# A decoder layer on eight cores: a new order for the first loads, merges and norms

## The chip, the cores and the metric

The kernel runs on the 8 cores of one Trainium2 chip. Each pair of cores takes one of four batches, and each core of a pair writes one half of the output columns. The cores exchange nothing while they run. The time is device microseconds of the slowest core, as a median over several runs.

## The reference, cut to what matters

The layer takes x (4 x 1024 x 512, float32) and does three things, each added to x:

```python
def _layernorm(x):  return (x - mean(x)) / sqrt(var(x) + 1e-5)

x = x + self_attention(_layernorm(x), Wq, bq, Wk, bk, Wv, bv)      # causal, one head of width 512
x = x + cross_attention(_layernorm(x), ctx_1024, ...)              # 16 heads, a key is seen by heads of its own class of 4
x = x + ffn(_layernorm(x), ...)                                    # base product + the best of 8 experts' adapter
# inside self_attention:
Q = x @ Wq.T + bq ; K = x @ Wk.T + bk ; V = x @ Wv.T + bv
Z = softmax(causal(Q @ K.T / sqrt(512))) @ V
```

Only the opening of the first part is touched by the change: loading, the first layer norm, the product of Wq and Wk, the queries and the values.

## The kernel before, in words

Every matrix product is done to nearly float32 accuracy by three passes in the reduced type fp32r. An operand is split in a rounded part (HI, a copy that rounds) and a rest (LO, the operand minus its HI), and HI.HI, HI.LO and LO.HI are summed (`product`, L342). So each operand costs one rounding, on ScalarE, and one rest, on VectorE.

Queries and keys are never formed apart. The weights are merged once into a matrix (Wq times Wk): `merge(k)` (L357) adds the share of the k-th 128 rows, 12 matmuls of 128x128 by 128x512 into the four upper PSUM banks, and there are KC = 4 of them. Ahead of each, `m_round(k)` (L935, ScalarE) makes two roundings, and `m_rest(k)` (L1158, VectorE) two rests. The scores are then z times merged times z transposed, with z the normalised x.

x is cut into TT = 8 tiles of 128 rows. For tile n: `ln_stats(n)` (L1124, VectorE: two instructions), `ln_rstd(n)` (L812, GpSimd: two small instructions), `ln_apply(n)` (L1137, VectorE: z), `transpose_z(n)` (L349, TensorE: four transposes into one PSUM bank), `z_hi(n)` (L917, ScalarE) and `z_lo(n)` (L1142, VectorE), which also hands the bank back. z, the statistics and the reciprocal deviation have two buffers each (index n % 2).

After that come, on TensorE: the bias row and its transposes (`bias_row`, `bias_columns`, L369 and L379), four `q_units` of 12 matmuls each for the first 512 rows (L406), which need the four merged banks and z tiles 0 to 3, then `class_all(0)` (L399: keys and values of the cross attention's first class, 24 matmuls 256 wide and two transposes) and `value_units` (L417: eight units of 12 matmuls, one for each tile). Every unit takes one of the PSUM banks 0 to 3 in strict rotation (`Units.take`, L66), and waits until VectorE has left that bank. For `q_units(0, (c,))` the bank is left by L1186, after ScalarE's L968. `rest_of_quarters` (L1169) makes the rests of the class's data in four instructions of 128x512, and `weights_rest` (L1148) the rests of the value weights in one of 128x2048.

The order of the work on each engine is written out by hand, one queue for each engine: TensorE from L595, SyncE (all loads) from L748, GpSimd from L863, ScalarE from L1026, VectorE from L1334. On each engine instructions run strictly in that order, and semaphores tie the engines together. GpSimd, once it has the eight `ln_rstd`, runs eight `add_bias` (L824), which add a bias row to the eight tiles of x, until about 45 us. TensorE starts with WARMING = 12 products of ones that nobody reads (L596; each shows as two matmuls), then waits for two small constants (the identity matrix and `smalls`, L598), and begins to merge.

Of the kernel before, what the change touches and what calls it, by code (L numbers as in the profile page):

```python
# [109 lines left out]
def decoder_layer(nc, t):  # L110
# [5 lines left out]
    with ctx:  # L116
# [40 lines left out]
        smalls = sb("smalls", KC + 3 * STRIDE + E + E * KC + 1)  # L157
        stats = sb("stats", 2, 6)
        mv = sb("mv", 2, 2)
        rstd = sb("rstd", 2, 2)  # L160
        shift = sb("shift", 2, 1)
        half = sb("half", 1)
# [41 lines left out]
        probs = view(r_p, 0, 2, S, dt=FP32)  # L204
        pT = view(r_pt, 0, 2, 2, TT, P)

        k_st = view(r_keys, 0, STRIDE, GH, KEYS)
# [46 lines left out]

        consts = sem("consts")
# [4 lines left out]
        m_hi, m_lo = sem("m_hi"), sem("m_lo")  # L260
        cls_in = [sem(f"cls_in{r}") for r in range(STRIDE)]
# [42 lines left out]

        NCONST = 2
        WARMING = 12
        QUARTERS = 4
# [30 lines left out]


        @block.tensor  # L340
        def _(pe):
# [7 lines left out]
            def transpose_z(n):  # L349
                out = units.take(pe, "z", n, split=True)  # L350
                pe.wait_ge(z_done, n + 1)
                for c in range(KC):
                    last = nc.tensor.transpose(out[:, c * P:(c + 1) * P], z[:, n % 2, c * P:(c + 1) * P], ident[:, :])  # L353
                last.then_inc(units.s_full("z", n), 1)


            def merge(k):  # L357
                pe.wait_ge(m_lo, 2 * (k + 1))
                for c in range(KC):
                    if k == 0:  # L360
                        units.take(pe, "merged", c, split=True, banks=4 + c)
                    out = units.view("merged", c)
                    for n, (a, r) in enumerate(PARTS):
                        last = nc.tensor.matmul(out, m_hl[:, a, k, 0, c * P:(c + 1) * P], m_hl[:, r, k, 1, :],  # L364
                                                start=(k == 0 and n == 0), stop=(k == KC - 1 and n == len(PARTS) - 1))
                    if k == KC - 1:
                        last.then_inc(units.s_full("merged", c), 1)
# [48 lines left out]

            def value_units():  # L417
                pe.wait_ge(wv_lo, 1)
                for i in range(QT, TT):
                    units.left(pe, "z", i)  # L420
                for i in range(TT):
# [288 lines left out]
        def _(sp):  # L710
# [41 lines left out]
            load_m(1)  # L752
            load_x(1)
            load_m(2)
            load_x(2)
            load_m(3)
            load_x(3)
            load_x(4)
            load_x(5)
            sp.dma_start(wv_raw[:, LO, :, :], t["s_wvT"]).then_inc(wv_in, 16)  # L760
            load_x(6)
            load_x(7)
            load_class(0)
# [47 lines left out]
        def _(pool):  # L811
            def ln_rstd(n):  # L812
                pool.wait_ge(mv_done, n + 1)
                nc.gpsimd.tensor_scalar(rstd[:, n % 2, 0:1], mv[:, n % 2, 1:2], EPS, None, ALU.add).then_inc(var_eps, 1)  # L814
                pool.wait_ge(var_eps, n + 1)
                nc.gpsimd.tensor_tensor(rstd[:, n % 2, 1:2], rstd[:, n % 2, 0:1], half[:, :], ALU.pow
                                        ).then_inc(rstd_done, 1)

            def ln_shift(n):
                pool.wait_ge(rstd_done, n + 1)  # L820
                nc.gpsimd.tensor_scalar(shift[:, n % 2, :], mv[:, n % 2, 0:1], rstd[:, n % 2, 1:2], -1.0,
                                        ALU.mult, ALU.mult).then_inc(shift_done, 1)
# [93 lines left out]
        def _(act):  # L916
# [4 lines left out]
            def ln_apply(n):  # L921
                act.wait_ge(shift_done, n - FFN_LN + 1)
                units.filled(act, "z", n - 2)
                nc.scalar.activation(z[:, n % 2, :], xs[:, n % TT, :], ACT.Identity, scale=rstd[:, n % 2, 1:2],
                                     bias=shift[:, n % 2, :]).then_inc(z_done, 1)

# [101 lines left out]
            for k in range(KC):  # L1028
                m_round(k)
            act.wait_ge(consts, 16 * NCONST)  # L1030
            z_hi(0)
            z_hi(1)
            for c in range(KC):
                merged(c)
            z_hi(2)
            z_hi(3)
            nc.scalar.copy(bias_row_sb[0:2, :], units.filled(act, "bias_row")[0:2, :]).then_inc(units.s_free("bias_row"), 1)
            round_quarters(cls_in[0], cls_hi)
            round_weights(wv_in, wv_raw, wv, wv_hi)
            q_units(0, (0, 1))  # L1040
            z_hi(4)
            z_hi(5)
            q_units(0, (2, 3))
            z_hi(6)
            z_hi(7)
            class_all(0)
            for i in range(TT):
                nc.scalar.copy(v[:, HI, i, :], units.filled(act, "v", i)).then_inc(units.s_hi("v", i), 1)
                if i == TT // 2:
# [73 lines left out]
        def _(dve):  # L1123
            def ln_stats(n):  # L1124
# [8 lines left out]
                nc.vector.bn_stats(stats[:, n % 2, :], xs[:, i, :]).then_inc(stats_done, 1)  # L1133
                dve.wait_ge(stats_done, n + 1)
                nc.vector.bn_aggr(mv[:, n % 2, :], stats[:, n % 2, :]).then_inc(mv_done, 1)  # L1135

            def ln_apply(n):  # L1137
                dve.wait_ge(rstd_done, n + 1)
                nc.vector.tensor_scalar(z[:, n % 2, :], xs[:, n % TT, :], mv[:, n % 2, 0:1], rstd[:, n % 2, 1:2],
                                        ALU.subtract, ALU.mult).then_inc(z_done, 1)  # L1140
# [192 lines left out]

            m_rest(0)  # L1334
            ln_stats(0)
            dve.wait_ge(consts, 16 * NCONST)
# [3 lines left out]
            m_rest(1)  # L1340
            ln_stats(1)
            ln_apply(0)
            m_rest(2)
            ln_apply(1)
            m_rest(3)
            z_lo(0)
            ln_stats(2)
            ln_stats(3)
            ln_apply(2)
            z_lo(1)  # L1350
# [26 lines left out]
            class_all(0)  # L1377
            dve.wait_ge(causal_in, 16)
            for i in range(TT):
                nc.vector.tensor_tensor(v[:, LO, i, :], units.rounded(dve, "v", i), v[:, HI, i, :].bitcast(FP32),  # L1380
                                        ALU.subtract).then_inc(units.s_free("v", i), 1)
# [183 lines left out]
```

## Time and profile before

| | |
|---|---|
| median of 3 runs | 390.95 us (390.5 to 391.08) |
| profiled execution, span of the slowest core (core 6) | 389.4 us |
| spans of the eight cores | 385.3 to 389.4 us |
| busy: TensorE matmul, VectorE, ScalarE, GpSimd | 94%, 72%, 43%, 32% |
| chain that ended last, by engine | TensorE 74%, VectorE 17%, the rest 9% |

The profiled execution has its span of 389.4 us, from the first to the last instruction; the median of the runs is 1.55 us above it, for what lies around the span. "Idle" of an engine is the time in which it waited before an instruction. A matmul of 512 columns occupies TensorE some 0.227 us, so a unit of 12 takes 2.72 us.

### The profile page before, as it was taken

To read this page: it belongs to the slowest core of one execution; us is meant where nothing else is said; L and a number is where in the kernel's file an instruction comes from. 1 tells how busy PE (TensorE), PEld (TensorE's weight loads), DVE (VectorE), ACT (ScalarE), POOL (GpSimd) and SP (SyncE) were. 2 spreads that over 40 slices of the span, in tenths; PEclk is the share of its full clock that TensorE was granted. 3 is DMA by queue.
4 is the path that set the end of the run, shared out by engine and by line. 5 is a ranking of instruction groups with operands and counts; after the bars stand their busy time and mean duration, and the time that the engine had idled before them with its cause. 6 is when DMAs were issued, how large, how long until landed. Compare 5 with 4: busy or idle time off the path is not lost.

```text
span 389.4 us, 5237 instructions; the slowest of 8 cores (385.3 to 389.4 us)
## 1 busy us (share of the span) xinstructions
PE 366.8 (94%) x1894; PEld 285.7 (73%) x1894; DVE 280.1 (72%) x485; ACT 165.9 (43%) x310; POOL 125.3 (32%) x133
## 2 busy tenths in 40 slices
PE   6999799999999998989959999999999999999995
PEld 6867688988888886746526567545888888887994
DVE  2789654574474568688998968954779996776845
ACT  2484214343234321354544542682524664455710
POOL 4229601200010033336746765521744310000061
PEclk9899999999999999969978999999999999999999
DMA  7950140420504750144212242005020000000013
GB/s 205 299 188 1 14 162 0 119 58 0 177 2 135 197 129 14 28 109 140 66 39 63 64 147 64 3 8 210 0 69 0 1 3 0 0 2 0 2 40 108
DMA packets 12138, 27.88 MB, mean 72 GB/s; under 512 B 1937, under 2 KB 5138, under 8 KB 10706
## 3 DMA queue, kind: packets, MB, share of 16 engines
q1 hardware_dynamic: 12034, 27.17, 24.1%
q0 software_dynamic: 80, 0.39, 0.3%
q8 instruction: 15, 0.25, 0.3%
q14 instruction: 9, 0.07, 0.1%
HBM read 19.04 MB, written 2.10 MB: 54 GB/s over the span
## 4 chain that ended last, share of the span: by engine, by line
PE 74%; DVE 17%; ACT 2%; issue 2%; DMA 2%; POOL 1%; SPq 0%; DVEq 0%; ACTq 0%; POOLq 0%
PE psum L345 43%; PE psum L567 11%; PE psum L459 5%; DVE cmx L1234 4%; PE psum L364 3%; PE psum L490 3%; PE psum L520 2%; PE psum L510 2%; PE psum L353 2%; DVE cmx_hl L1239 2%; DMA smalls<-in_smalls 2%; DVE zt L1155 1%; PE psum L532 1%; DVE cwq L1174 1%; DVE cmx_hl L1241 1%
## 5 line engine op out<-in xcount | busy, mean ns | idle before, releaser
L1234 DVE TENSOR_REDUCE cmx<-psum 128x2 f32<-128x512 f32 x64 | 41.9, 681 | 10.2 <-PE psum L490 9.6
L997 ACT ACTIVATE f_v<-psum 128x512 f32<-128x512 f32 x64 | 34.7, 595 | 28.4 <-PE psum L510 28.4
L1289 DVE SCALAR_TENSOR_TENSOR f_zt<-psum,smalls,f_v 128x512 f32<-128x512 f32 x64 | 43.3, 742 | 0.0
L841 POOL TENSOR_TENSOR f_pt<-f_v 128x512 f32<-128x512 f32 x24 | 31.1, 1305 | 33.5 <-PE psum L520 17.1
L490 PEld LDWEIGHTS psum<-keys,wv 97*128 97x128 f32 x128 | 23.9, 206 | 22.1 <-issue 18.0
L814 POOL TENSOR_SCALAR rstd<-mv 128x1 f32<-128x1 f32 x24 | 6.1, 256 | 102.9 <-DVE mv L1135 102.6
L490 PE MATMUL psum<-keys,wv 97*128 97x256 f32 x128 | 29.2, 317 | 8.1 <-DVE cmx L1234 7.9
L345 PE MATMUL psum<-zt,q 128*128 128x256 f32 (+2 forms) x192 | 34.1, 332 | 0.0
L1022 ACT ACTIVATE f_zt<-f_zt 128x1024 f32<-128x1024 f32 x32 | 33.5, 1052 | 1.3 <-DVE f_zt L1289 1.3
L1015 ACT ACTIVATE f_p<-psum,smalls 128x512 f32<-128x512 f32 x16 | 11.0, 688 | 49.0 <-PE psum L345 49.0
L345 PEld LDWEIGHTS psum<-zt,q 128*128 128x128 f32 x192 | 29.6, 190 | 3.1
L459 PE MATMUL psum<-v,pt 128*128 128x512 f32 x108 | 27.0, 396 | 0.3 <-DVE inv L1179 0.3
L510 PE MATMUL psum<-wv,keys 99*128 99x512 f32 x64 | 24.3, 449 | 1.3 <-ACT f_v L997 1.1
L345 PE MATMUL psum<-wv,zt 128*128 128x512 f32 x108 | 24.9, 390 | 0.0
L345 PE MATMUL psum<-q,cwq 128*128 128x512 f32 x96 | 24.0, 398 | 0.5 <-DVE f_p L1247 0.5
L830 POOL TENSOR_TENSOR xs<-xs,vec 128x512 f32<-128x512 f32 x16 | 24.2, 1539 | 0.0
L345 PEld LDWEIGHTS psum<-wv,zt 128*128 128x128 f32 x108 | 20.2, 188 | 4.2
L567 PE MATMUL psum<-pt,v 128*128 128x512 f32 x96 | 23.0, 390 | 0.1
L567 PE MATMUL psum<-pt,keys 128*128 128x512 f32 x96 | 23.1, 389 | 0.0
L345 PE MATMUL psum<-zt 128*128 128x512 f32 x96 | 23.0, 394 | 0.0
L345 PE MATMUL psum<-zt,a 128*128 128x512 f32 x96 | 22.8, 393 | 0.2 <-DVE zt L1145 0.2
L459 PEld LDWEIGHTS psum<-v,pt 128*128 128x128 f32 x108 | 19.6, 188 | 4.2 <-issue 0.5
(150 smaller groups left out, 717.0 us busy)
## 6 DMA issues: line engine op xcount, KB each, us to landing
f_cwq<-in_classes SPq DMA_DIRECT2D x4, 1024.0 KB, 7.4
f_v<-in_s_wqk SPq DMA_DIRECT2D x4, 512.0 KB, 7.8
xs<-in_x SPq DMA_DIRECT2D x8, 256.0 KB, 10.4
wv<-p SPq DMA_DIRECT2D x16, 128.0 KB, 2.5
wv<-inv SPq DMA_DIRECT2D x16, 128.0 KB, 2.6
f_wv<-in_s_wvT SPq DMA_DIRECT2D x1, 1024.0 KB, 13.0
cross_keys<-inv SPq DMA_DIRECT2D x4, 256.0 KB, 6.7
keys<-cross_keys SPq DMA_DIRECT2D x4, 256.0 KB, 3.5
```

What stands on the lines that cost most here:

```text
L345: last = nc.tensor.matmul(out, lhs(a, c), rhs(r, c), start=(c == 0 and n == 0), stop=(c == KC - 1 and n == len(PARTS) - 1))
L364: last = nc.tensor.matmul(out, m_hl[:, a, k, 0, c * P:(c + 1) * P], m_hl[:, r, k, 1, :], start=(k == 0 and n == 0), stop=(k == KC - 1 and ...
L459: last = nc.tensor.matmul(out, pT[:, i % 2, a, j, :], v[:, r, j, :], start=(j == 0 and n == 0), stop=(j == i and n == len(PARTS) - 1))
L490: last = nc.tensor.matmul(sps[:, s, q % 2 * KEYS:(q % 2 + 1) * KEYS], q_st[0:BY_QUERY, n % 2, j, q * P:(q + 1) * P], k_st[0:BY_QUERY, r, j ...
L510: nc.tensor.matmul(stps[:, c, :], k_st[0:BY_KEY, n % STRIDE, j, c * P:(c + 1) * P], q_st[0:BY_KEY, n % 2, j, :], start=True, stop=True).th ...
L567: last = nc.tensor.matmul(out, w2[e // (E // 2)][:, a, e % (E // 2), c * P:(c + 1) * P], h[:, u % 3, r, :], start=(n == 0), stop=(n == len ...
L830: nc.gpsimd.tensor_tensor(xs[:, i, :], xs[:, i, :], vec[:, :], ALU.add).then_inc(xb_done, 1)
L841: nc.gpsimd.tensor_tensor(cp_sum[:, j, :], cpT[:, n % 2, j, 0, :], cpT[:, n % 2, j, 1, :], ALU.add).then_inc(cp_added, 1)
L997: nc.scalar.activation(cpT[:, n % 2, j, c, :], stps[:, c, :], ACT.Exp, scale=cross_scale).then_inc(cp_done, 1)
L1022: nc.scalar.activation(diff[:, u % 2, at, :], diff[:, u % 2, at, :], ACT.Square, accum_out=sq[:, part, u // E, u % E:u % E + 1]).then_inc( ...
L1234: nc.vector.tensor_reduce(cmx[:, k // 2 % 4, at:at + 2], sps[:, s, :].rearrange("p (a n) -> p a n", a=2), AX.X, ALU.max).then_inc(cmax_don ...
L1289: nc.vector.scalar_tensor_tensor(diff[:, u % 2, c, :], units.filled(dve, "rec", u, c), b2[:, e, c:c + 1], zf[:, blk, c, :], ALU.add, ALU.s ...
```

## The change

It reorders the first 60 us and enlarges some buffers.

- Loads (SyncE): the first three pieces of the merged weights, then x tile 0, then the fourth piece, the identity, x tiles 1 and 2, `smalls`, x tiles 3 to 7, the value weights, the class data. Before, the pieces and the x tiles alternated, and the identity and `smalls` stood third and fourth.
- TensorE: 15 warming products instead of 12; no wait for the constants ahead of `merge(0)`; `merge(0)`, `(1)`, `(2)` in a row, a wait for the identity, `transpose_z(0)`, `merge(3)`, then the other three transposes. Three value units come ahead of `class_all(0)`, the other five behind it; each of the last four waits for its own z tile.
- The two rests of the fourth weight piece move from VectorE to GpSimd, with `ln_rstd(0)` ahead of them and `ln_rstd(1)` between them. The rests of the value weights move from VectorE (one instruction) to GpSimd (four of 128x512), with `ln_rstd(6)` and `(7)` between them.
- Eight buffers instead of two for the statistics, and a buffer of its own for each of the first eight z tiles, in memory that later holds the transposed probabilities.
- VectorE: its queue is put in a new order to match; the four class rests now stand together between the rests of the third and the fourth query unit, and z tiles 6 and 7 are made before z tiles 4 and 5 are split. ScalarE: the four merged banks come directly after z tile 0, and the value weights are rounded before the class data.

```diff
-        WARMING = 12
+        WARMING = 15
+        def z_of(n):
+            return z_first[:, n, :] if n < TT else z[:, n % 2, :]
@@ TensorE
             def merge(k):
-                pe.wait_ge(m_lo, 2 * (k + 1))
+                if k < KC - 1:
+                    pe.wait_ge(m_lo, 2 * (k + 1))
+                else:
+                    pe.wait_ge(m_last, 2)
...
-            pe.wait_ge(consts, 16 * NCONST)
             merge(0)
             merge(1)
+            merge(2)
+            pe.wait_ge(ident_in, 16)
             transpose_z(0)
-            merge(2)
+            merge(3)
             transpose_z(1)
-            merge(3)
             transpose_z(2)
...
+            value_units(range(0, 3))
             class_all(0)
-            value_units()
+            value_units(range(3, TT))
@@ SyncE
-            load_m(0)
+            for k in range(KC - 1):
+                load_m(k)
             load_x(0)
-            sp.dma_start(ident[:, :], t["ident"]).then_inc(consts, 16)
+            load_m(KC - 1)
+            sp.dma_start(ident[:, :], t["ident"]).then_inc(ident_in, 16)
+            load_x(1)
+            load_x(2)
             sp.dma_start(smalls[:, :], t["smalls"]).then_inc(consts, 16)
...
+            for i in range(3, TT):
+                load_x(i)
             sp.dma_start(wv_raw[:, LO, :, :], t["s_wvT"]).then_inc(wv_in, 16)
@@ GpSimd
-            for n in range(TT):
+            ln_rstd(0)
+            for w in range(2):
+                pool.wait_ge(m_hi, 2 * (KC - 1) + w + 1)
+                nc.gpsimd.tensor_tensor(m_hl[:, LO, KC - 1, w, :], m_raw[:, LO, KC - 1, w, :],
+                                        m_hl[:, HI, KC - 1, w, :].bitcast(FP32), ALU.subtract).then_inc(m_last, 1)
+                if w == 0:
+                    ln_rstd(1)
+            for n in range(2, QT + 2):
                 ln_rstd(n)
+            for c in range(KC):
+                pool.wait_ge(wv_hi, c + 1)
+                nc.gpsimd.tensor_tensor(wv[:, LO, c, :], wv_raw[:, LO, c, :], wv[:, HI, c, :].bitcast(FP32),
+                                        ALU.subtract).then_inc(wv_lo, 1)
+                if c < 2:
+                    ln_rstd(QT + 2 + c)
@@ VectorE
-            m_rest(0)
+            for k in range(KC - 1):
+                m_rest(k)
             ln_stats(0)
+            ln_stats(1)
+            ln_apply(0)
+            ln_stats(2)
+            ln_apply(1)
+            ln_stats(3)
...
+            ln_apply(2)
             z_lo(0)
...
             for c in range(KC):
                 merged(c)
-            z_lo(2)
-            z_lo(3)
+            for i in range(1, QT):
+                z_lo(i)
...
+            q_units(0, (0,))
             ln_stats(6)
             ln_stats(7)
-            q_units(0, (0,))
-            rest_of_quarters(cls_hi, cls_lo, 0, range(2))
             q_units(0, (1,))
-            rest_of_quarters(cls_hi, cls_lo, 0, range(2, QUARTERS))
+            ln_apply(6)
+            ln_apply(7)
             z_lo(4)
-            ln_apply(6)
             z_lo(5)
-            ln_apply(7)
             q_units(0, (2,))
-            weights_rest(wv_hi, wv_raw, wv, wv_lo)
+            rest_of_quarters(cls_hi, cls_lo, 0)
             q_units(0, (3,))
             z_lo(6)
             z_lo(7)
```

## Rows read from the trace of the kernel before

**Rows 1.** Span and mean granted TensorE clock of the slowest core.
```profile
core 6: 389.4 us, clock 0.976
```
**Rows 2.** Timeline, TensorE, core 6: start, us, engine, line, what, count, [idle before].
```profile
1.01 4.94 PE L597 MATMUL psum<-ones 128*128 128x128 f32 x24 [1.01 <-POOL ones L864]
8.28 7.34 PE L364 MATMUL psum<-v 128*128 128x512 f32 x24 [2.33 <-DMA smalls<-in_smalls]
...
19.00 3.02 PE L364 MATMUL psum<-v 128*128 128x512 f32 x12
...
24.98 2.98 PE L345 MATMUL psum<-zt,a 128*128 128x512 f32 x12 [0.23 <-DVE zt L1145]
...
43.28 1.71 PE L345 MATMUL psum<-cwq 128*128 128x256 f32 x12 [1.53 <-DVE q L1186]
...
44.96 22.06 PE L345 MATMUL psum<-wv,zt 128*128 128x512 f32 x96
```
**Rows 3.** Timeline, TensorE: first merges of core 3, first value unit of core 1.
```profile
8.45 7.32 PE L364 MATMUL psum<-v 128*128 128x512 f32 x24 [2.09 <-DVE v L1161]
...
44.04 6.19 PE L345 MATMUL psum<-wv,zt 128*128 128x512 f32 x26
```
**Rows 4.** Timeline, ScalarE, core 6: roundings of weight pieces one and four.
```profile
4.90 1.14 ACT L938 CAST v<-f_v 128x512 fp32r<-128x512 f32 x2 [2.68 <-DMA f_v<-in_s_wqk]
...
15.18 1.14 ACT L938 CAST v<-f_v 128x512 fp32r<-128x512 f32 x2 [1.98 <-DMA f_v<-in_s_wqk]
```
**Rows 5.** Tile xs, the load issued at 5.4 us (x tile 3), and its landing.
```profile
L712 SPq DMA_DIRECT2D xs<-in_x x1: 647/647/647, 5.4 to 5.4; - x1
...
DMA to landing us min/median/max: 10.4/10.4/10.4
```
**Rows 6.** Windows, core 6: stretch, us, engines' busy time, clock, DMA share, GB/s.
```profile
5.00:10.00 5.00, 2.67 (x13) 2.15 (x12) 2.42 (x6) 1.39 (x3) 0.81 (x2) 0.86 0.97 242
10.00:15.00 5.00, 5.00 (x19) 3.99 (x18) 4.17 (x8) 1.93 (x4) 1.29 (x2) 0.79 0.97 299
40.00:45.00 5.00, 3.44 (x28) 3.20 (x27) 4.42 (x4) 1.06 (x2) 4.95 (x3) 1.00 0.00 0
```
**Rows 7.** Timeline, VectorE, core 6: rests of the merged banks and of two z tiles.
```profile
21.05 2.48 DVE L1165 TENSOR_TENSOR a<-psum,a 128x512 fp32r<-128x512 f32 x4
23.45 1.28 DVE L1145 TENSOR_TENSOR zt<-psum,zt 128x512 fp32r<-128x512 f32 x2
24.64 0.68 DVE L1133 BATCH_NORM_STATS2 stats<-xs 128x6 f32<-128x512 f32 x1
```
**Rows 8.** One line each, ns min/median/max: weight rests, class rests (short windows), GpSimd adds.
```profile
L1161 DVE TENSOR_TENSOR v<-f_v,v x8: 685/687/693, 5.5 to 16.4; 128x512 fp32r<-128x512 f32 x8
L1174 DVE TENSOR_TENSOR cwq<-f_cwq,cwq x1: 682/682/682, 30.7 to 30.7; 128x512 fp32r<-128x512 f32 x1
L1174 DVE TENSOR_TENSOR cwq<-f_cwq,cwq x1: 1775/1775/1775, 31.3 to 31.3; 128x512 fp32r<-128x512 f32 x1
L1139 DVE TENSOR_SCALAR z<-xs,mv,rstd x1: 908/908/908, 37.0 to 37.0; 128x512 f32<-128x512 f32 x1
L830 POOL TENSOR_TENSOR xs<-xs,vec x1: 1744/1744/1744, 32.5 to 32.5; 128x512 f32<-128x512 f32 x1
L851 POOL TENSOR_TENSOR a<-f_a,a x4: 1285/1293/1299, 208.6 to 230.5; 128x512 fp32r<-128x512 f32 x4
```
**Rows 9.** Groups by line and form, VectorE, 27 to 45 us.
```profile
L1186 DVE SCALAR_TENSOR_TENSOR q<-psum,key_bias,q 128x512 fp32r<-128x512 f32 x4 | 2.9, 734 | 0.0
L1150 DVE TENSOR_TENSOR wv<-f_wv,wv 128x2048 fp32r<-128x2048 f32 x1 | 2.7, 2691 | 0.0
```
**Rows 10.** A later stall of core 6: VectorE, then TensorE, then the window behind it.
```profile
195.46 4.37 DVE L1155 TENSOR_TENSOR zt<-f_zt,zt 128x512 fp32r<-128x512 f32 x1
...
200.58 0.77 PE L490 MATMUL psum<-keys,wv 97*128 97x256 f32 x2 [4.58 <-DVE cmx L1234]
...
200.00:202.00 2.00, 1.42 (x5) 1.26 (x5) 1.93 (x5) 0.19 (x1) 0.00 (x0) 0.50 0.00 0
```

More of the change, by code:

```diff
@@ L157, in decoder_layer @@
         smalls = sb("smalls", KC + 3 * STRIDE + E + E * KC + 1)
[L158 to L161, printed above, removed]
+        stats = sb("stats", TT, 6)
+        mv = sb("mv", TT, 2)
+        rstd = sb("rstd", TT, 2)
+        shift = sb("shift", TT, 1)
         half = sb("half", 1)
@@ L205, in decoder_layer @@
         pT = view(r_pt, 0, 2, 2, TT, P)
+        z_first = view(r_pt, 0, TT, D, dt=FP32)
         k_st = view(r_keys, 0, STRIDE, GH, KEYS)
@@ L253, in decoder_layer @@
         units = Units(psum, range(4), full, hi, free)
-        consts = sem("consts")
+        consts, ident_in = sem("consts"), sem("ident_in")
         causal_in = sem("causal_in")
@@ L259, in decoder_layer @@
         bq_split = sem("bq_split")
-        m_hi, m_lo = sem("m_hi"), sem("m_lo")
+        m_hi, m_lo, m_last = sem("m_hi"), sem("m_lo"), sem("m_last")
         cls_in = [sem(f"cls_in{r}") for r in range(STRIDE)]
@@ L303, in decoder_layer @@
         block = ctx.enter_context(nc.Block())
-        NCONST = 2
-        WARMING = 12
+        WARMING = 15
         QUARTERS = 4
@@ L352, in transpose_z @@
                 for c in range(KC):
-                    last = nc.tensor.transpose(out[:, c * P:(c + 1) * P], z[:, n % 2, c * P:(c + 1) * P], ident[:, :])
+                    last = nc.tensor.transpose(out[:, c * P:(c + 1) * P], z_of(n)[:, c * P:(c + 1) * P], ident[:, :])
                 last.then_inc(units.s_full("z", n), 1)
             def merge(k):
-                pe.wait_ge(m_lo, 2 * (k + 1))
+                if k < KC - 1:
+                    pe.wait_ge(m_lo, 2 * (k + 1))
+                else:
+                    pe.wait_ge(m_last, 2)
                 for c in range(KC):
@@ L415, in q_units, with value_units @@
                             lambda r, d: zT[:, r, d, blk * BLK:(blk + 1) * BLK]).then_inc(units.s_full("q", blk, c), 1)
[L417 to L421, printed above, removed]
+            def value_units(tiles):
+                if 0 in tiles:
+                    pe.wait_ge(wv_lo, KC)
+                for i in tiles:
+                    if i >= QT:
+                        units.left(pe, "z", i)
                     out = units.take(pe, "v", i, split=True)
@@ L813, in ln_rstd @@
                 pool.wait_ge(mv_done, n + 1)
-                nc.gpsimd.tensor_scalar(rstd[:, n % 2, 0:1], mv[:, n % 2, 1:2], EPS, None, ALU.add).then_inc(var_eps, 1)
+                nc.gpsimd.tensor_scalar(rstd[:, n % TT, 0:1], mv[:, n % TT, 1:2], EPS, None, ALU.add).then_inc(var_eps, 1)
                 pool.wait_ge(var_eps, n + 1)
-                nc.gpsimd.tensor_tensor(rstd[:, n % 2, 1:2], rstd[:, n % 2, 0:1], half[:, :], ALU.pow
+                nc.gpsimd.tensor_tensor(rstd[:, n % TT, 1:2], rstd[:, n % TT, 0:1], half[:, :], ALU.pow
                                         ).then_inc(rstd_done, 1)
@@ L820, in ln_shift @@
                 pool.wait_ge(rstd_done, n + 1)
-                nc.gpsimd.tensor_scalar(shift[:, n % 2, :], mv[:, n % 2, 0:1], rstd[:, n % 2, 1:2], -1.0,
+                nc.gpsimd.tensor_scalar(shift[:, n % TT, :], mv[:, n % TT, 0:1], rstd[:, n % TT, 1:2], -1.0,
                                         ALU.mult, ALU.mult).then_inc(shift_done, 1)
@@ L923, in ln_apply @@
                 units.filled(act, "z", n - 2)
-                nc.scalar.activation(z[:, n % 2, :], xs[:, n % TT, :], ACT.Identity, scale=rstd[:, n % 2, 1:2],
-                                     bias=shift[:, n % 2, :]).then_inc(z_done, 1)
+                nc.scalar.activation(z_of(n), xs[:, n % TT, :], ACT.Identity, scale=rstd[:, n % TT, 1:2],
+                                     bias=shift[:, n % TT, :]).then_inc(z_done, 1)
             def round_weights(loaded, raw, dst, done):
@@ L1029, in _ @@
                 m_round(k)
-            act.wait_ge(consts, 16 * NCONST)
             z_hi(0)
-            z_hi(1)
             for c in range(KC):
                 merged(c)
+            z_hi(1)
             z_hi(2)
@@ L1037, in _ @@
             nc.scalar.copy(bias_row_sb[0:2, :], units.filled(act, "bias_row")[0:2, :]).then_inc(units.s_free("bias_row"), 1)
-            round_quarters(cls_in[0], cls_hi)
-            round_weights(wv_in, wv_raw, wv, wv_hi)
+            act.wait_ge(consts, 16)
+            for c in range(KC):
+                round_rows(wv_in, wv_raw, wv, c, wv_hi)
             q_units(0, (0, 1))
@@ L1042, in _ @@
             z_hi(5)
+            round_quarters(cls_in[0], cls_hi)
             q_units(0, (2, 3))
@@ L1045, in _ @@
             z_hi(7)
-            class_all(0)
             for i in range(TT):
+                if i == 3:
+                    class_all(0)
                 nc.scalar.copy(v[:, HI, i, :], units.filled(act, "v", i)).then_inc(units.s_hi("v", i), 1)
@@ L1132, in ln_stats @@
                     dve.wait_ge(z_done, n - 1)
-                nc.vector.bn_stats(stats[:, n % 2, :], xs[:, i, :]).then_inc(stats_done, 1)
+                nc.vector.bn_stats(stats[:, n % TT, :], xs[:, i, :]).then_inc(stats_done, 1)
                 dve.wait_ge(stats_done, n + 1)
-                nc.vector.bn_aggr(mv[:, n % 2, :], stats[:, n % 2, :]).then_inc(mv_done, 1)
+                nc.vector.bn_aggr(mv[:, n % TT, :], stats[:, n % TT, :]).then_inc(mv_done, 1)
             def ln_apply(n):
                 dve.wait_ge(rstd_done, n + 1)
-                nc.vector.tensor_scalar(z[:, n % 2, :], xs[:, n % TT, :], mv[:, n % 2, 0:1], rstd[:, n % 2, 1:2],
+                nc.vector.tensor_scalar(z_of(n), xs[:, n % TT, :], mv[:, n % TT, 0:1], rstd[:, n % TT, 1:2],
                                         ALU.subtract, ALU.mult).then_inc(z_done, 1)
@@ L1332, in output @@
                                         ).then_inc(units.s_free("o", i), 1)
-            m_rest(0)
+            for k in range(KC - 1):
+                m_rest(k)
             ln_stats(0)
-            dve.wait_ge(consts, 16 * NCONST)
+            ln_stats(1)
[3 more added lines that the diff above has]
+            ln_stats(3)
+            dve.wait_ge(consts, 16)
             nc.vector.tensor_copy(bq_hl[:, :, HI], bq).then_inc(bq_split, 1)
@@ L1376, in _ @@
             z_lo(7)
-            class_all(0)
             dve.wait_ge(causal_in, 16)
             for i in range(TT):
+                if i == 3:
+                    class_all(0)
                 nc.vector.tensor_tensor(v[:, LO, i, :], units.rounded(dve, "v", i), v[:, HI, i, :].bitcast(FP32),
```

20 lines of the change are left out of this document (removed).

## The prediction

> **What bounds the kernel now.** I read the cores first, then the page's chain and groups, then the timelines of each engine up to 75 us, because the change ends there. Core 6 is the slowest [rows 1]; a stall at 196 to 200 us, shorter on most other cores, is part of that [rows 10]. TensorE is on the last chain for 74% of the span. In the opening it is held by others in turn. The first merge waits 2.33 us for `smalls` [rows 2]; the first piece of the weights is there at 4.90 and the fourth at 15.18 us [rows 4]; the fourth merge starts at 19.00 and the first query unit at 24.98 us [rows 2]. Then VectorE is late: the second class product waits 1.53 us for L1186, and the value units start at 44.96 us [rows 2]. They take 8 x 2.72 = 21.8 us, to 66.7 us; the row shows 22.06, which has the last matmul's drain in it. From there on the order of work is unchanged, and TensorE is nearly full, so the end of the value units is where the change is to be measured. I replay the new order up to there with durations of this trace.
>
> **Weights ahead of x.** In front of the fourth piece's end there stood 2908 KB of loads (four pieces of 512, three x tiles of 256, 64 and 28 KB of small ones); now it is 2304 KB. At 299 GB/s [rows 6] 604 KB are 2.1 us. The small ones moved few bytes in a stretch of only 242 GB/s, which over 5 us is 285 KB or 1 us short of 299, and they stand behind now. So piece four comes at 15.18 - 2.1 - 1.0 = 12.1 us; bounds are 11.0 (the 1792 KB behind piece one at 299 GB/s, 6.1 us) and 12.6 us (at the old pace of 2396 KB in 10.3 us). x tile 1 follows 320 KB later, at 12.1 to 14.0; I take 12.3, near the early end, since nearly all that is left in front of it comes in large pieces. x tile 3 has the same bytes in front of it as before and lands at 5.4 + 10.4 = 15.8 us [rows 5].
>
> **First merge.** 24 warming matmuls took 4.94 us [rows 2], so 30 take 6.17 and end at 7.18 us. The rests of piece one are ready at 4.90 + 0.62 + 2 x 0.69 = 6.9 us [rows 4, 8]. The constants no longer hold it, but the longer warm-up takes most of what that frees: 8.28 becomes 7.2. Three merges are 3 x 2.72 = 8.16, to 15.4 us, at full clock if pieces two and three keep ahead of them (some 6.7 and 8.4 us at that rate, and 1.9 us for rounding and rests, against 9.9 and 12.6). The transpose adds 0.44: 15.8 us.
>
> **Two rests on GpSimd.** One costs 1.29 us there [rows 8] against 0.69 on VectorE. GpSimd runs `ln_rstd(0)` to 12.1, the first rest to 13.3, `ln_rstd(1)`, which needs x tile 1 and its statistics (12.3 + 0.9), to 14.4, the second rest to 15.7 us. `merge(3)` is behind it and starts at 15.8 instead of 19.00: 3.2 us earlier. With x tile 1 at 14.0 it would be 17.5.
>
> **What is late next.** VectorE. Statistics of tile 3 can't start before 15.8; with them, the bias split, two applies and one z rest (0.87 + 0.35 + 1.05 + 0.63) it is at 18.9 us, then four merged rests, 2.48, and now three z rests instead of two, 1.9 [rows 7]. The first query unit starts at 23.3 instead of 24.98. Half of the 3.2 us are gone.
>
> From 23.2 on VectorE's own queue: statistics of 4 and 5 (1.7), applies 4 and 5 with their waits for GpSimd (1.6), key bias, wait for ScalarE and first query rest (1.7), statistics of 6 and 7 (1.7), second query rest (0.7), applies 6 and 7 and a wait for `ln_rstd(7)` (2.3), two z rests and the third query rest (1.9). That is 11.6 us. A price comes on top that the trace shows at 31 us: a VectorE instruction that reads and writes SBUF alone goes from 0.68 to 1.775 us beside a GpSimd add, and the GpSimd add from 1.29 to 1.744 [rows 8]. Applies pay it too, 0.91 for 0.55. Three applies meet the new value-weight rests on GpSimd, each up to 1.1 us: +2.4. Together 14.0: the third query rest ends at 37.2 us, and there the first value unit can start, 7.7 us ahead of its old place, but it was moved ahead of the class product (3.1 us of work and 1.53 of waiting).
>
> **The new hole.** Banks rotate: value unit 0 takes the bank of query unit 2, value unit 1 that of query unit 3. VectorE leaves that one only after the four class rests, which now stand between. GpSimd runs `add_bias` from about 36 us on, beside all of them. The pair's period is 1.29 + 0.45 = 1.74 us, so the rests cost 0.9 + 3 x 1.7 = 6.0, and L1186 0.68 [rows 8, 9]: left at 43.9 us. Value unit 0 covers 2.72 of it, 37.3 to 40.0. TensorE stands 3.9 us. (Before, this place held the one rest of 2.69 us, L1150 [rows 9], which GpSimd has now.) Alone the rests would cost 4 x 0.62, and the hole be 0.5 us.
>
> The Trainium skill, "SBUF — State Buffer", section "Who interferes with whom", has this as an exclusive lock: what starts second "fully blocks" for the whole instruction. Taken at its word a period would be 0.68 + 1.29 = 1.97 us and the hole 4.6 us; the row with 1.744 is shorter, and I go by it.
>
> From 43.9 us seven value units, 19.0, and the class product, 2.9, lead to 65.8 us against 66.7: 0.9 us gained without regard to the clock.
>
> **The clock.** After the 2.33 us of idling the first merges ran at less: granted 0.86 and 0.79 in two stretches of 5 us [rows 6], which is (0.14 + 0.21) x 5 / 0.5 = 3.5 us at the lower level, 1.2 GHz. Core 3 with 2.09 us idle took the same 7.32 us for 24 matmuls [rows 3]. Behind 4.58 us it stood at 0.50 too [rows 10], but the 1.53 us at 41.7 left it at 1.00 [rows 6]. So a hole of 3.9 us should bring 3.5 us at the lower level, of which up to 1 us may fall in the hole: 1.2 to 1.75 us of lost work, I take 1.45. The start loses its low stretch in return, which is already in the 7.2 us above, and only cores 3 and 6 had it.
>
> **Sum.** Core 6: -0.9 + 1.45 = +0.55 us. The other cores started their value units as early as 44.04 [rows 3] and have nothing of the first merges to win back: up to 0.9 us more. Which core is the slowest is settled by later stalls, so I take +0.85: span 390.2 for 389.4. With the 1.55 us that the median lies above it: 391.8 us, 0.2% slower.
>
> What I count as nothing: eight buffers (no wait for a z or statistics buffer stands on the chain in the old trace); three value units ahead of the class product (the same work); the later class product, which issues the load of the next class 6 us later, at 51 us. Even if it took the 10.4 us of a load in the opening's traffic [rows 5], roundings and rests (4.7 us) would be done at 66.1, just before TensorE wants them. If that cover went, TensorE would wait for it one for one.
>
> **The rivals.**
>
> (a) The class rests do not meet `add_bias`, or hardly. Place: VectorE between the third and fourth L1186. Price: 3.4 us less, and without a hole no low clock, 1.45. That gives 391.8 - 4.9 = 386.9 us, faster; it decides once the four take less than about 4 us together. For it: L1174 alone takes 0.68. Against: GpSimd is busy 4.95 of 5 us in 40 to 45 [rows 6], and it now starts its adds later, having more to do first.
>
> (b) The hole is there, but the clock stays: 391.8 - 1.45 = 390.35 us. For it only the 1.53 us case.
>
> (c) The loads are later: x tile 1 at 14.0 or x tile 3 a microsecond behind 15.8. The second GpSimd rest, `merge(3)` and all of VectorE's queue move by 1.1 to 1.9 us: about 393.3.
>
> (d) A class rest is kept out by several GpSimd instructions in a row, as L1155 was for 4.37 us [rows 10]: 2.6 us more, 394.4.
>
> (e) Nothing comes through: the shift in the opening is lost in later stalls that differ from core to core, as that of rows 10 does: 390.95.
>
> **How the numbers follow.** Forecast 0.45 (own range 390.8 to 392.8), (a) 0.14, half of it in a milder form at 389, (b) 0.10, (c) 0.12, (d) 0.07, (e) 0.12. A difference under 0.2%, 0.8 us, can't be told from none. Slower by more: 0.26 of the forecast, most of (c) and (d): 0.42. Faster: (a), half of (b), a little of the rest: 0.24. Within: 0.34. The range leaves out (d) and the full form of (a): 388.9 to 393.4 us.
>
> **What would show it.** The fourth merge starts near 15.8 and the first query unit near 23.3 us; the second value unit has 3 to 4 us of idle ahead of it, with L1186 as releaser; L1174's first four take 1.7 us on average but one; the clock shows 0.50 somewhere in 43 to 47 us; the last value unit ends after 67 us. The forecast is wrong if the idle ahead of value unit 1 is under 2 us, or if the four L1174 take under 4 us.

## The result and the profile after

The changed kernel takes 392.63 us against 390.5 us for the kernel before, both medians of 21 runs. In some executions the cores of one die show a lower granted clock over their whole span and take some per cent longer, so the ratios and all further times leave these out (392.3 against 390.4 us), and of the changed kernel's profile, where cores 0, 1, 4 and 5 stood at 0.90 to 0.91, only cores 2, 3, 6 and 7 are read. The ratio is 1.005, with a 95% interval of 1.0032 to 1.0067: slower by half a per cent, 2.0 us. The prediction said 391.8 us.

First the spans and the mean granted clock of these four, which answer to [rows 1]:

```profile
core 2: 388.0 us, clock 0.977
core 3: 388.0 us, clock 0.978
core 6: 388.1 us, clock 0.981
core 7: 390.0 us, clock 0.978
```

The timeline of TensorE, changed kernel, core 6, answers to [rows 2] (columns as there). Rows of VectorE and of GpSimd on the same core follow in the same fence:

```profile
15.88 3.04 PE L372 MATMUL psum<-v 128*128 128x512 f32 x12 [0.78 <-POOL v L877]
...
23.13 3.01 PE L350 MATMUL psum<-zt,a 128*128 128x512 f32 x12 [1.05 <-DVE zt L1166]
...
43.09 8.57 PE L350 MATMUL psum<-wv,zt 128*128 128x512 f32 x24 [3.67 <-DVE q L1207]
...
68.23 1.59 PE L350 MATMUL psum<-zt,q 128*128 128x256 f32 x12
...
35.50 0.74 DVE L1207 SCALAR_TENSOR_TENSOR q<-psum,key_bias,q 128x512 fp32r<-128x512 f32 x1
36.16 6.22 DVE L1195 TENSOR_TENSOR cwq<-f_cwq,cwq 128x512 fp32r<-128x512 f32 x4
42.30 0.74 DVE L1207 SCALAR_TENSOR_TENSOR q<-psum,key_bias,q 128x512 fp32r<-128x512 f32 x1
...
44.15 0.68 DVE L1397 TENSOR_TENSOR v<-psum,v 128x512 fp32r<-128x512 f32 x1
...
35.50 12.16 POOL L836 TENSOR_TENSOR xs<-xs,vec 128x512 f32<-128x512 f32 x8
```

The fourth merge starts 3.1 us earlier than in [rows 2] and the first query unit 1.85 us earlier. Then comes what the change has put there: the four class rests, `L1195`, stand between two query rests, `L1207`. They take 6.22 us beside GpSimd's eight adds, and TensorE waits 3.67 us ahead of value unit 1. Behind the wait 24 matmuls take 8.57 us; at full clock the same row takes 5.75 (in e2 below), two units of 2.72 and the last matmul's drain.

The windows of core 6 show that the clock was low. The columns are the stretch, its length, busy time of TensorE, its weight loads, VectorE, ScalarE and GpSimd, then granted clock, DMA share and GB/s. The first two rows and the third answer to [rows 6]:

```profile
5.00:10.00 5.00, 5.00 (x30) 4.37 (x30) 3.47 (x6) 2.65 (x5) 0.00 (x0) 1.00 0.88 259
10.00:15.00 5.00, 5.00 (x25) 4.04 (x23) 3.48 (x9) 1.14 (x2) 3.48 (x6) 1.00 0.98 316
40.00:45.00 5.00, 1.91 (x5) 1.53 (x6) 4.97 (x7) 0.04 (x1) 5.00 (x5) 0.74 0.01 2
...
42.00:43.00 1.00, 0.00 (x0) 0.00 (x0) 1.00 (x3) 0.00 (x0) 1.00 (x1) 0.69 0.00 0
43.00:44.00 1.00, 0.91 (x2) 0.81 (x3) 1.00 (x3) 0.00 (x0) 1.00 (x2) 0.50 0.00 0
...
48.00:49.00 1.00, 1.00 (x4) 0.81 (x3) 0.00 (x0) 0.38 (x1) 0.00 (x0) 0.50 0.00 0
49.00:50.00 1.00, 1.00 (x6) 0.79 (x5) 0.73 (x2) 0.20 (x1) 0.00 (x0) 0.90 0.00 0
```

The opening is now at full clock (0.86 and 0.79 before). The clock falls near 42.4 us, inside the wait, and is back near 49.2: 6.8 us at the lower level, 1.2 GHz. Core 7 had the same, and there too it began inside the wait. Cores 2 and 3 waited as long but had 3.4 us of it, and it began 0.4 and 1.1 us after their matmuls had resumed:

```profile
43.95 7.33 PE L350 MATMUL psum<-wv,zt 128*128 128x512 f32 x24 [3.71 <-DVE q L1207]
```

This is core 2: 7.33 us for the same 24 matmuls, a loss of 1.6 where core 6 lost 2.8.

Core 7 is the slowest of the four. Its ScalarE shows the third and the fourth weight piece late (first two rows, which answer to [rows 4]), and TensorE (the others) what follows:

```profile
11.64 1.14 ACT L957 CAST v<-f_v 128x512 fp32r<-128x512 f32 x2 [2.62 <-DMA f_v<-in_s_wqk]
13.62 1.14 ACT L957 CAST v<-f_v 128x512 fp32r<-128x512 f32 x2 [0.83 <-DMA f_v<-in_s_wqk]
...
19.05 3.04 PE L372 MATMUL psum<-v 128*128 128x512 f32 x12 [1.24 <-POOL v L877]
...
26.30 2.97 PE L350 MATMUL psum<-zt,a 128*128 128x512 f32 x12 [1.05 <-DVE zt L1166]
...
46.26 8.46 PE L350 MATMUL psum<-wv,zt 128*128 128x512 f32 x24 [3.70 <-DVE q L1207]
```

On core 6 these pieces were there at 8.34 and 11.25 us. The rests of piece three stand ahead of the first statistics in VectorE's queue and `ln_rstd(0)` ahead of the weight rests in GpSimd's, so the late third piece moves everything behind it by 3.2 us.

To compare kernels I read one landmark on all cores: the start of the first score products, right behind the last value unit. In the kernel before it lies between 65.94 and 66.93 us, mean 66.4. This is the row of core 6 in the kernel before:

```profile
66.86 1.59 PE L345 MATMUL psum<-zt,q 128*128 128x256 f32 x12
```

In the changed kernel it is 67.86, 68.14, 68.23 and 71.30 on cores 2, 3, 6 and 7, mean 68.9; without core 7 and its late weights the mean is 68.1, 1.7 us later than before. On these four the rest of the span is then 318.7 to 320.1 us, and 320.7 in the kernel before (median span 387.1 less 66.4). So the whole loss is made ahead of the score.

Nor is it a loss of single cores. Over the 16 runs behind the median of 392.3 us the mean span of a core is 388.35 us, and the slowest core lies 2.05 us above that mean; in the kernel before (18 runs beside the experiments) these are 386.99 and 1.93. So the typical core has become slower, by 1.4 us (1.0 to 2.0 against the three groups of the experiments taken singly), and not the slowest alone.

### The profile page after: what moved, and what is told of

Read it like the earlier page. It is cut to its first block, busy times and chain, and to the rows that moved or that the text cites. A ratio compares the mean times of both kernels' runs of the same rounds, so it can differ in the third digit from the quotient of the medians.

```text
span 402.0 us, 5257 instructions; the slowest of 8 cores (388.0 to 402.0 us)
## 1 busy us (share of the span) xinstructions
PE 384.2 (96%) x1900; PEld 303.3 (75%) x1900; DVE 278.6 (69%) x482; ACT 166.1 (41%) x313; POOL 131.8 (33%) x139
## 4 chain that ended last, share of the span: by engine, by line
PE 72%; DVE 18%; DMA 2%; POOL 2%; ACT 2%; issue 2%; SPq 1%; DVEq 0%; ACTq 0%; POOLq 0%
PE psum L350 43%; PE psum L576 11%; PE psum L468 7%; DVE cmx L1255 4%; PE psum L529 2%; PE psum L499 2%; DMA xs<-in_x 2%; PE psum L519 2%; DVE cmx_hl L1260 2%; PE psum L358 2%; DVE cwq L1195 2%; DVE f_pt L1160 1%; DVE cmx_hl L1262 1%; PE psum L541 1%; PE psum L452 1%
## 5 line engine op out<-in xcount | busy, mean ns | idle before, releaser
L350 PE MATMUL psum<-zt,q 128*128 128x256 f32 (+2 forms) x192 | 37.9, 358 | 0.0
L350 PEld LDWEIGHTS psum<-zt,q 128*128 128x128 f32 x192 | 33.2, 213 | 3.3
L468 PE MATMUL psum<-v,pt 128*128 128x512 f32 x108 | 30.8, 439 | 0.1
L350 PE MATMUL psum<-wv,zt 128*128 128x512 f32 x108 | 28.9, 431 | 1.1 <-DVE q L1207 1.1
L350 PEld LDWEIGHTS psum<-wv,zt 128*128 128x128 f32 x108 | 23.0, 215 | 6.0 <-DVE q L1207 1.6
L350 PE MATMUL psum<-zt,a 128*128 128x512 f32 x96 | 26.2, 436 | 0.0
L468 PEld LDWEIGHTS psum<-v,pt 128*128 128x128 f32 x108 | 22.8, 219 | 4.2 <-issue 0.4
L350 PEld LDWEIGHTS psum<-zt,a 128*128 128x128 f32 x96 | 20.7, 219 | 4.5 <-issue 0.5
```

The lines of the kernel that those rows point to most:

```text
L350: last = nc.tensor.matmul(out, lhs(a, c), rhs(r, c), start=(c == 0 and n == 0), stop=(c == KC - 1 and n == len(PARTS) - 1))
L468: last = nc.tensor.matmul(out, pT[:, i % 2, a, j, :], v[:, r, j, :], start=(j == 0 and n == 0), stop=(j == i and n == len(PARTS) - 1))
```

## The experiments

"Score" is the mean of the landmark over the cores of one profiled execution: four in the changed kernel, six in e7, all eight elsewhere. The kernel before stood at 391.5 us beside e1 to e4, and at 390.4 beside e5 to e8 and beside e9 and e10. So kernels of different groups are to be compared by their ratio to it, or by the score. A ratio without an interval is a mere quotient of medians of one to four runs.

| kernel | us | ratio to before (95%) | score |
|---|---|---|---|
| before | 391.5, 390.4, 390.4 | | 66.4 |
| changed | 392.3 | 1.0032 to 1.0067 | 68.9 |
| e1, class rests behind query rest 3 | 388.8 | 0.9884 to 0.9948 | 64.3 |
| e2, hole filled | 390.8 | 0.9962 to 1.0035 | 66.6 |
| e3, adds later | 386.7, 387.0 | 0.988 | 62.9 |
| e4, e1 and e3 | 386.2 | 0.9823 to 0.9888 | 62.7 |
| e6, e4 without the two weight rests on GpSimd | 385.5 | 0.987 | 62.1 |
| e10, e6 again | 385.0 | 0.9842 to 0.9888 | 61.8 |
| e8, e4 with class product first | 394.6 | 1.011 | 68.8 |
| e5, before with adds later | 387.4 | 0.992 | 63.2 |
| e9, e5 again | 385.6 | 0.985 to 0.9903 | 62.8 |
| e7, before with freed first merge | 391.8 (one run) | 1.004 | 66.8 |

**e1: the hole's order undone.** My theory is that of the prediction: the class rests between two query rests make the wait, and the wait makes the low clock.

```diff
             q_units(0, (2,))
-            rest_of_quarters(cls_hi, cls_lo, 0)
             q_units(0, (3,))
             z_lo(6)
             z_lo(7)
+            rest_of_quarters(cls_hi, cls_lo, 0)
```

> The changed kernel with one thing moved on VectorE: the rest of query unit 3 and the rests of z tiles 6 and 7 come ahead of the four class rests. Theory (the hole of 3.7 us ahead of value unit 1, and the low clock behind it, make the change slower): value unit 1 then waits for nothing, the clock stays at 1.00 in 40 to 52 us, and the time falls below the changed kernel's 392.6 by 3.7 + 1.9 to 3.1 us: 385.8 to 387.0, 0.99 of the kernel before. Rival (the opening is at no fault, the change loses in later stages, where its phase is another): the hole goes, and the time stays within 1 us of 392.6.

Measured: 388.8 us. TensorE, then VectorE, of core 6:

```profile
37.60 8.43 PE L350 MATMUL psum<-wv,zt 128*128 128x512 f32 x36
46.16 3.13 PE L350 MATMUL psum<-cwq 128*128 128x256 f32 x24
...
50.29 13.91 PE L350 MATMUL psum<-wv,zt 128*128 128x512 f32 x60 [0.78 <-DVE v L1397]
...
39.59 6.52 DVE L1195 TENSOR_TENSOR cwq<-f_cwq,cwq 128x512 fp32r<-128x512 f32 x4
```

The wait is gone and three value units run at full clock. That bears the cause out. The time is 1.8 us above the range that I expected. Of that, 1.1 us is the higher level of this group (the ratio is 0.9916, and I had 0.99); the four rests still take 6.52 us beside the adds, and the value rests queue behind them (the 0.78 us ahead of value unit 3).

**e2: the wait kept, TensorE busy in it.** Fifteen products of ones into a bank that is not in use stand ahead of value unit 1. They compute nothing that is used.

```diff
+                    if i == 1:
+                        for _ in range(FILL):
+                            nc.tensor.matmul(psum[:, 7, 0:P], ones[:, :], ones[:, :], start=True, stop=True)
```

> The changed kernel with 15 products of ones (30 matmuls, some 3.1 us, nobody reads them) on TensorE between value units 0 and 1, so that it is busy while it would wait for the bank; nothing else is moved. Theory (the low clock is a cost of its own, brought by the idling): value unit 1 starts where it did, near 43.1 us on core 6, the clock stays at 1.00 behind it, and the time falls by what the low stretch took, 1.9 to 3.1 us: 389.5 to 390.7. Rival (the waiting alone costs, and the low clock would be made good later): no change against 392.6, within 0.6.

```profile
39.60 3.51 PE L432 MATMUL psum<-ones 128*128 128x128 f32 x30
43.47 5.75 PE L351 MATMUL psum<-wv,zt 128*128 128x512 f32 x24 [0.36 <-DVE q L1211]
...
45.00:50.00 5.00, 5.00 (x27) 4.28 (x26) 3.50 (x5) 1.18 (x2) 3.10 (x3) 1.00 0.00 0
```

Value unit 1 starts even 0.4 us later than in the changed kernel (43.09), but its 24 matmuls take 5.75 us and not 8.57, and the window behind it (last row) has the clock at 1.00. The score is at 66.6 instead of 68.9 (68.1 without core 7), and the time 390.8, with a ratio of one to the kernel before within its interval. So the wait itself gives back just what the opening had won (score within 0.2 us of the kernel before), and the low clock behind it is the rest of the loss. It is the score that shows this: by time alone the interval of e2 just touches that of the changed kernel.

**e3 and e4: the other party of the contention moved.** GpSimd waits for the class rests ahead of its adds; e4 has the edit of e1 besides.

```diff
+            pool.wait_ge(cls_lo, QUARTERS)
             for n in range(TT):
                 add_bias(n)
```

> The changed kernel with a wait on GpSimd: its eight adds of the bias row start only once VectorE has finished the four class rests. Theory (the hole is as long as it is because the rests share the port with the adds): the four rests take 2.5 us instead of 6.2, value unit 1 starts 3.0 to 3.7 us earlier, its idling is under 0.8 us and the clock stays up; 386 to 387.5. The adds end near 50 us, and the first sum that needs them is after 75 us. Rival (the rests are slow for another reason): they stay at 1.5 us each and the time at 392.6.

> Both: rests of query unit 3 and z tiles 6, 7 first, and the adds on GpSimd after the class rests. If the hole is all that there is, it is already closed by the order alone, and this is like that one within 0.5 us (385.8 to 387.0). If the port costs more than the hole, it is faster than either.

Core 6 of e3, TensorE and VectorE:

```profile
37.39 8.66 PE L350 MATMUL psum<-wv,zt 128*128 128x512 f32 x36
...
37.12 2.48 DVE L1196 TENSOR_TENSOR cwq<-f_cwq,cwq 128x512 fp32r<-128x512 f32 x4
```

The four rests are back at 2.48 us, 0.62 each, and the hole is gone with the order of the change untouched. At 386.7 and 387.0 us e3 lies 2 us below e1: to keep the adds away is worth more than the order. Both together are 0.6 us faster still, which two runs of e3 can't tell from nothing.

**e5: is the change needed for that?** The same wait in the kernel before, which has nothing of the change.

```diff
             for n in range(TT):
                 ln_rstd(n)
+            pool.wait_ge(wv_lo, 1)
             for n in range(TT):
                 add_bias(n)
```

> The kernel before, unchanged but for one wait: GpSimd starts its eight adds of the bias row once VectorE has finished the value weights' rests. Theory (the adds lengthen VectorE's two-operand instructions in the old opening too): the four class rests take 2.6 us together instead of 5.2, the value units start 1.5 to 2.5 us earlier than 44.96, the 1.53 us of idling ahead of the second class product shrink, and the time is 388.5 to 389.8 against 390.5. Rival (in the old order TensorE hides it): within 0.5 us of the kernel before.

It brought more than I expected: 387.4 us. e9 is the same kernel again, to have an interval.

> The kernel before with the one added wait, for a ratio with an interval beside the kernel before on one chip. Theory (the adds of GpSimd that run while VectorE takes the rests of the class tiles are what holds the value units): 387.0 to 388.0 us, a ratio of 0.991 to 0.995, from the undisturbed runs of the first look, 387.12 to 387.95 against 390.17 and 390.55. Rival (the first look fell well by chance): 389.5 to 390.5, a ratio within 0.3% of one.

Core 6 of e9, TensorE, VectorE and GpSimd, against [rows 2, 8, 9]:

```profile
37.86 3.12 PE L345 MATMUL psum<-cwq 128*128 128x256 f32 x24
...
40.96 22.06 PE L345 MATMUL psum<-wv,zt 128*128 128x512 f32 x96
...
30.31 1.28 DVE L1175 TENSOR_TENSOR cwq<-f_cwq,cwq 128x512 fp32r<-128x512 f32 x2
...
36.28 2.28 DVE L1151 TENSOR_TENSOR wv<-f_wv,wv 128x2048 fp32r<-128x2048 f32 x1
...
38.64 10.52 POOL L830 TENSOR_TENSOR xs<-xs,vec 128x512 f32<-128x512 f32 x8 [7.87 <-DVE wv L1151]
```

Everything on VectorE that met the adds is shorter: the class rests 1.28 us for each pair, the weight rest 2.28 instead of 2.69. The wait ahead of the second class product is gone, and the value units start at 40.96 instead of 44.96 us. GpSimd's eight adds cost 10.52 us, 1.31 each, where they took 12.16 in the changed kernel. Their later end costs nothing that shows: from the score on the cores take 320.4 us on average, and 320.7 in the kernel before. One line makes the kernel before 1.2% faster (ratio 0.985 to 0.9903): my 387.0 to 388.0 for e9 was 1.4 us too high, but the theory holds and the rival falls.

**e6: the two weight rests back on VectorE**, in a kernel that is e4 otherwise.

```diff
             ln_rstd(0)
-            for w in range(2):
-                pool.wait_ge(m_hi, 2 * (KC - 1) + w + 1)
-                nc.gpsimd.tensor_tensor(m_hl[:, LO, KC - 1, w, :], m_raw[:, LO, KC - 1, w, :],
-                                        m_hl[:, HI, KC - 1, w, :].bitcast(FP32), ALU.subtract).then_inc(m_last, 1)
-                if w == 0:
-                    ln_rstd(1)
+            ln_rstd(1)
@@ VectorE
             ln_stats(0)
+            m_rest(KC - 1)
             ln_stats(1)
```

> The version with the query rest first and the adds later (386.2 us), with the two rests of the fourth weight piece back on VectorE, between the statistics of x tiles 0 and 1. Theory (GpSimd's 1.29 us each, and the lock it puts on VectorE's second apply, cost more than VectorE's 0.69, which fall in its wait for x tile 1): the idling of 0.5 to 1.2 us ahead of the fourth merge goes, the first query unit starts 0.5 to 1.2 us earlier, 385.0 to 385.8. Rival (VectorE is the bound of the opening, so that anything given back to it costs): 1.3 us later, 387.5.

Core 6 of e6, first query unit:

```profile
23.71 3.00 PE L350 MATMUL psum<-zt,a 128*128 128x512 f32 x12 [1.41 <-DVE zt L1162]
```

The time came as expected, 385.5 us, but hardly by the way that I had in mind. The wait of 1.17 us ahead of the fourth merge (core 6 of e4) is gone, yet the first query unit starts only 0.2 us earlier than in e4 (23.94), not 0.5 to 1.2: it waits for VectorE instead. And e4 has the lower ratio of the two, 0.9856 against 0.987, so no gain in time is shown.

> The changed kernel with the third query rest and z_lo(6), z_lo(7) ahead of the class rests, the added wait ahead of GpSimd's adds, and the fourth piece's rests back on VectorE. Theory (with the wait in both, the early loads are still worth something, because the value units start 3 us earlier than in the kernel before with the wait: 37 us on core 6 against 40): 385.0 to 386.0, 1.5 to 2.5 us under the other kernel of this call. Rival (an earlier value unit is given back before the end, since the class product follows the class tiles and not the loads): within 0.8 us of the other kernel.

TensorE of core 6 in e10:

```profile
37.30 8.44 PE L350 MATMUL psum<-wv,zt 128*128 128x512 f32 x36
45.57 3.04 PE L350 MATMUL psum<-cwq 128*128 128x256 f32 x24
...
48.58 13.89 PE L350 MATMUL psum<-wv,zt 128*128 128x512 f32 x60
```

e10 has the earliest score of all, 0.9 us below e4, and e6 is 0.6 below it, so the two rests on GpSimd bring nothing here; in time the intervals of e4 and e10 overlap. And at 385.0 us e10 is only 0.6 us below e9, the kernel before with one wait, and these intervals overlap too; the pair e5 and e6 stood 1.9 us apart (387.4 and 385.5). Value units that start 3.7 us earlier are worth 0.5 us at the score on core 6 (62.31 against 62.85) and 1.0 us in the mean of the cores, because the class product of 3.1 us now stands behind them. Here the rival of e10 held (within 0.8 us of the other kernel), not my 1.5 to 2.5.

**e7: the freed first merge alone,** in the kernel before.

```diff
-        WARMING = 12
+        WARMING = 15
@@ TensorE
-            pe.wait_ge(consts, 16 * NCONST)
             merge(0)
             merge(1)
+            pe.wait_ge(consts, 16 * NCONST)
             transpose_z(0)
```

> The kernel before with the part on the first merge alone: 15 warming products, and the wait for the two constants behind the second merge. Theory (that part is worth next to nothing, as the second weight piece comes at 9.65 us): the low clock at 9 to 12 us of two cores is gone, value units start within 0.5 us of the old place, time within 0.6 us of the kernel before. Rival (it is a part of the gain in the opening): 0.8 to 1.5 us faster.

```profile
6.95 3.01 PE L364 MATMUL psum<-v 128*128 128x512 f32 x12
11.66 3.04 PE L364 MATMUL psum<-v 128*128 128x512 f32 x12 [1.71 <-DVE v L1161]
...
45.16 5.06 PE L345 MATMUL psum<-wv,zt 128*128 128x512 f32 x21
```

Core 6: the first merge starts 1.3 us earlier and the second waits 1.71 us for the second weight piece. The value units start at 45.16 against 44.96: the part is worth nothing by itself. The time rests on one run, 391.8 us, and adds little to that.

**e8: the class product back ahead of the value units,** in e4, on TensorE, ScalarE and VectorE.

```diff
-            value_units(range(0, 3))
             class_all(0)
-            value_units(range(3, TT))
+            value_units(range(TT))
```

> The version with the query rest first and the adds later (386.2 us), with the class product back ahead of all value units, as in the kernel before. Theory (the three value units moved ahead cover the time in which VectorE makes the class rests): TensorE idles 3.5 to 4.5 us ahead of the class product, the clock falls behind that, 1.2 GHz for 3 to 7 us, and the time is 4 to 7 us longer, 390 to 393. Rival (the place of the three units doesn't matter once the rests run alone): within 1 us of 386.2.

```profile
42.24 4.50 PE L350 MATMUL psum<-cwq 128*128 128x256 f32 x24 [4.29 <-DVE cwq L1195]
...
46.72 22.06 PE L350 MATMUL psum<-wv,zt 128*128 128x512 f32 x96
```

And the window of that core:

```profile
40.00:45.00 5.00, 2.76 (x13) 2.76 (x14) 2.19 (x4) 0.00 (x0) 2.73 (x3) 0.69 0.00 0
```

On TensorE of core 6 in this order the product waits 4.29 us for the rests, and 24 matmuls take 4.50 instead of 3.04 us at a clock of 0.69. At 394.6 us it lies above the 390 to 393 that I had expected, 8 us above e4, and 6.1 us above it at the score: the wait is paid, and so is the clock (4.29 and 1.46 us). So the three value units ahead of the product are what the change's late class rests need.

## Why the prediction was right, and where it was not

**Weights ahead, first merge, GpSimd rests: right on core 6.** Piece four came at 11.25 us (forecast 12.1, bound 11.0), the merges ran at full clock, `merge(3)` started at 15.88 (15.8), the first query unit at 23.13 (23.3). The first merge came a microsecond early, at 6.23 us (7.2), as the 30 warming matmuls took 5.42 us and not 6.17. Nothing came of it, because `merge(3)` waited for GpSimd's rests, as the text has it.

**VectorE's queue: right within 0.9 us.** Value unit 0 started at 36.43 us on core 6 (37.3). From the first query unit on that is 13.3 us, where I had 14.0. The price beside GpSimd was right: the three applies that met its rests took 1.50, 1.16 and 1.51 us, 2.5 more than three of 0.55 (2.4).

**The new hole: right.** The releaser, the place and the cause are those of the text. The four rests took 6.22 us (6.0), one of them 1.17 and the others 1.75 to 1.78, and the idle time was 3.67 us (3.9), 3.69 to 3.71 on the other cores. The 24 matmuls behind it began at 43.09 (43.9). e1 and e3 each took away one of its two conditions, and the wait went both times.

Of the lock that "fully blocks", in the Trainium skill, "SBUF — State Buffer", section "Who interferes with whom", the trace shows a slightly milder form: taken at its word the period would be 1.97 us, and here a pair of rest and add repeated every 1.7 us, as the prediction's 1.74 from the row had it. Another rule of that section, that a VectorE operation with at most one input in SBUF does not meet GpSimd, as long as it is outside its two-port modes, agrees with the row of `L1397`: from PSUM and SBUF it took 0.68 us amid the adds. One SBUF input alone does not settle it, as the applies above have only one tensor in SBUF and did pay.

**The clock: mechanism right, size wrong.** This is the step that failed. The text has "a hole of 3.9 us should bring 3.5 us at the lower level", and takes 1.45 us for it. Cores 2 and 3 had 3.4 us, nearly all of it in work, and lost 7.33 - 5.75 = 1.6 us: there the size was right too. Cores 6 and 7 had 6.8 us and lost 2.8 and 2.7, nearly twice the term. I had taken the length of one low stretch, that of [rows 6], for all of them. The trace of the kernel before already held a longer one, behind the stall of [rows 10] on the same core (windows as in [rows 6]):

```profile
198.00:200.00 2.00, 0.00 (x0) 0.00 (x0) 2.00 (x2) 0.10 (x1) 1.28 (x2) 0.95 0.00 0
...
204.00:206.00 2.00, 2.00 (x8) 1.26 (x5) 0.53 (x1) 0.10 (x1) 1.12 (x1) 0.50 0.43 101
206.00:208.00 2.00, 2.00 (x19) 0.75 (x17) 1.38 (x3) 2.00 (x4) 2.00 (x3) 0.85 0.37 89
```

With 200 to 204 us at 0.50 as well, that is again 6.8 us at the lower level. Core 6 then comes out as -0.8 for the earlier hole, +1.35 for the clock, and +0.3 because the seven value units and the class product took 22.3 us without the low clock and not 21.9: 0.85 later than forecast at the score, and the row says 68.23 against 66.86 + 0.55 = 67.41. e2 shows the term by itself: the same wait with TensorE busy gave 66.6 at the score.

**Which core is slowest: right number, other reason.** I had 390.2 us for the slowest span, and core 7 had 390.0. But I had added the 0.85 us from the other cores' earlier start. In fact core 6 came to 388.1 in spite of its later score: after the score it had 319.9 us left, against 389.4 - 66.86 = 322.5 before, as the stall of [rows 10] was not there (no wait of core 6 between 190 and 212 us is longer than 1.63 us). And core 7 was late by 3.2 us, with weights at 11.64 and 13.62 us. That is a form of rival (c), which I had for x tiles and for 1.1 to 1.9 us. The two misses nearly cancel, and that is luck. That a late piece moves the time of other executions too is not shown: in them the slowest core lies hardly further above the mean core than before the change (2.05 and 1.93 us).

**The rivals.** (a) failed, as the rests do meet the adds. It was a fair measure, though: e3, which makes it true, gave 386.7 to 387.0 where I had 386.9. As the kernel before stood at 391.5 beside it, that is a gain of 4.7 us and not of 4.05, so the close agreement is in part luck. (b) failed: the clock fell on all four cores read. (d) is not there at this place. (e) failed: from the score on, every kernel takes 319 to 321 us on average over its cores, so what is won or lost in the opening comes through one for one.

**What stays open:** why the low stretch is 3.4 us on two cores and 6.8 on two others after the same wait, and why the stall of [rows 10] comes and goes.

## What to carry to other kernels

Before a rest or copy is moved on VectorE, look at what GpSimd does in that stretch. Where both read SBUF, the operation that nobody waits for should be held back by a wait: here one line was worth more than all of the reordering. And a wait of TensorE of some 4 us is to be priced with the work behind it at half the clock, for the longest low stretch in the trace, since the slowest core sets the time.

## What the runs showed of the hardware

- A rest of 128x512 from SBUF took 0.62 us alone (2.48 for four) and 1.56 to 1.63 on average beside GpSimd's adds (6.22 and 6.52 for four), of which all but the first of the four took 1.75 to 1.78 in the changed kernel. The adds took 1.31 us each alone in e9 and 1.71 to 1.75 where they met a rest (1.52 on average of the eight).
- With waits of 3.67 to 3.71 us TensorE was granted the lower level for 3.4 us on two cores and 6.8 us on two, which cost 1.6 and 2.7 to 2.8 us of work. With the wait filled by small products it stayed at 1.00.
- Loads issued in one order did not land at one pace on all cores: the third weight piece was there at 8.34 us on core 6 and 11.64 us on core 7 of the same execution.
